# Six more products that nobody reads in the last group's part of TensorE's list

**Profiler page.** How to read it: one execution, slowest core, us unless ns; L and a number is a source line. 1 busy time by engine, 2 the same in 40 slices (tenths; PEclk the granted TensorE clock), 3 DMA queues, 4 the chain that set the end, 5 groups by cost and what they waited for, 6 DMA issues and landing times.

```text
span 341.7 us, 6292 instructions
## 1 busy us (share of the span) xinstructions
PE 308.8 (90%) x2354; PEld 230.4 (67%) x2354; DVE 258.6 (76%) x533; ACT 166.1 (49%) x347; POOL 110.6 (32%) x117
## 2 busy tenths in 40 slices
PE   7889798999999999899999999999999869966665
PEld 2668586788668858666887779677767527541534
DVE  4194795466569999977999969799996846499672
ACT  2685679467338527645756454548262130431111
POOL 5161763171191051148525210684300005120000
PEclk9999999999999999999999999999999965998988
DMA  7685500100025001003400001024000000000000
GB/s 213 219 305 184 209 2 2 33 1 2 2 82 133 1 2 33 0 2 104 114 2 0 3 0 34 0 91 128 0 0 34 0 0 0 3 0 0 0 32 31
DMA packets 9261, 17.07 MB, mean 50 GB/s; under 512 B 2192, under 2 KB 5520, under 8 KB 8720
## 3 DMA queue, kind: packets, MB, share of 16 engines
q1 hardware_dynamic: 9232, 16.68, 15.5%
HBM read 14.84 MB, written 1.84 MB: 49 GB/s over the span
## 4 chain that ended last, share of the span: by engine, by line
PE 55%; issue 21%; DVE 12%; ACT 6%; POOL 3%; POOLq 0%; DVEq 0%; ACTq 0%
PE bank L652 50%; PE bank L759 3%; PE bank L659 2%; DVE xm L1393 2%; DVE xr L1329 1%; DVE probs L1293 1%; ACT v_bd L1048 1%; ACT hT L990 1%; DVE stats L1234 1%; DVE probs L1282 1%; DVE row_max L1287 1%; POOL probs L1613 1%; POOL rstd L1592 1%; ACT probs L1058 1%; POOL xm L1630 1%
## 5 line engine op out<-in xcount | busy, mean ns | idle before, releaser
L652 PE MATMUL bank<-hT,W 128*128 128x256 f32 x224 | 52.7, 384 | 2.7 <-ACT hT L990 1.8
L652 PEld LDWEIGHTS bank<-hT,W 128*128 128x128 f32 x224 | 41.3, 190 | 11.6 <-ACT hT L990 6.4
L1430 DVE TENSOR_TENSOR_SCAN wkv<-dec,wkv 128x512 f32<-128x512 f32 x32 | 38.9, 1235 | 0.0
L652 PE MATMUL bank<-xm,W 128*128 128x256 f32 (+1 forms) x144 | 35.1, 387 | 0.0
L1630 POOL TENSOR_TENSOR xm<-xm,xe 128x512 f32<-128x512 f32 x20 | 24.4, 1239 | 30.8 <-DVE xm L1393 30.8
L652 PEld LDWEIGHTS bank<-xm,W 128*128 128x128 f32 (+1 forms) x144 | 25.6, 185 | 9.8 <-issue 5.6
L1613 POOL TENSOR_TENSOR probs<-probs,mask1b 128x512 f32<-128x512 f32 x16 | 21.5, 1370 | 31.6 <-DVE probs L1282 31.6
L1282 DVE TENSOR_TENSOR probs<-bank,mask 128x512 f32<-128x512 f32 x32 | 20.7, 683 | 12.5 <-PE bank L652 6.6
L652 PE MATMUL bank<-W,hidden 128*128 128x256 f32 x128 | 29.8, 381 | 0.0
L1587 POOL TENSOR_TENSOR rstd<-var_eps,minus_half 128x2 f32<-128x2 f32 x8 | 5.6, 694 | 72.8 <-DVE var_eps L1256 72.8
L652 PEld LDWEIGHTS bank<-W,hidden 128*128 128x128 f32 x128 | 23.9, 190 | 4.7 <-issue 0.8
(11 more groups left out here) (144 smaller groups left out, 600.4 us busy)
## 6 DMA issues: line engine op xcount, KB each, us to landing
wkv<-v_rows SPq DMA_DIRECT2D x18, 256.0 KB, 4.5
W<-weights_dram SPq DMA_DIRECT2D x1, 2048.0 KB, 7.6
W<-weights_dram SPq DMA_DIRECT2D x2, 1024.0 KB, 5.1
W<-weights_dram SPq DMA_DIRECT2D x1, 1280.0 KB, 7.6
x_in<-x_in_dram SPq DMA_DIRECT2D x4, 256.0 KB, 3.0
ctx_in<-ctxT_dram SPq DMA_DIRECT2D x4, 256.0 KB, 3.0
W<-weights_dram SPq DMA_DIRECT2D x1, 768.0 KB, 6.1
v_rows<-vT SPq DMA_DIRECT2D x3, 256.0 KB, 2.0
```

What stands on the lines that cost most here:

```text
L652: return nc.tensor.matmul(o, lhsT, rhs, start=start, stop=stop, **kw)
L1430: v.tensor_tensor_scan(line, lines(dec, n), line, 0.0, ALU.mult, ALU.add).then_inc(s_scanned, 1)
```

**Timings so far.**

- Median of 3 runs: 345.85 us (343.77 to 347.55)
- Time of the profiled execution: 343.6 us
- Its span: 341.7 us
- Mean granted TensorE clock: 0.968
- TensorE matmul busy: 308.8 us, 90%
- VectorE / ScalarE / GpSimd busy: 258.6 / 166.1 / 110.6 us
- Granted clock in each stretch of 2 us from 276 to 288 us: 0.50
- The same, 288 to 290 us, then 290 to 308 us: 0.69, then 1.00
- The same, 308 to 310, 310 to 312, 312 to 314 us: 0.93, 0.50, 0.72
- The same, 330 to 332, 332 to 334 us: 0.55, 0.60

**Computes.**

```
# layer 0 (x, ctx: 16 x 64 x 256; 16 heads of 16)
h  = layernorm(x);  x = x + attention(q(h), k(h), v(h), mask1) @ w_ao + b_ao
h  = layernorm(x);  x = x + attention(q(h), k(ctx), v(ctx), mask2) @ w_co + b_co
h  = layernorm(x);  x = x + gelu(h @ w1 + b1) @ w2 + b2
# layer 1 (RWKV-6; 32 heads of 8)
xa = ln(x);  sx = previous_token(xa) - xa
xxx = tanh((xa + sx * maa_x) @ maa_w1)                      # lora_in
xm = xa + sx * (maa_stack + xxx_f @ maa_w2_f), f = k,w,v,r,g  # mix
w  = exp(-exp(time_decay + tanh(xw @ td_w1) @ td_w2))
r, k, v = xr @ Wr.T, xk @ Wk.T, xv @ Wv.T                   # kvr
state = w * state + outer(k, v) per head; y = r @ state     # kv, scan, prod, wkv_sum
x  = x + (group_norm(y) * silu(xg @ Wg.T)) @ Wo.T
x  = x + sigmoid(xr2 @ Wfr.T) * (relu(xk2 @ Wfk.T)**2 @ Wfv.T)   # channel mixing
```

**Change tried.** The number of `warm` steps goes from 7 to 13. Six new ones stand in TensorE's list between `wkv_out.0.2` (group 2's output projection) and `wkv_sum.2.3`; the two old ones near the end are renumbered from 5 and 6 to 11 and 12. No other list changes.

```diff
-WARM_FIRST, WARM = 5, 7
+WARM_FIRST, WARM = 5, 13
...
-    heads_turn.0.2:7 mlp_up.3.3:4 mlp_down.1.3 mlp_down.2.3 y_turn.0.2:7 mlp_down.3.3 wkv_out.0.2:7 norm_turn.3.3:7
-    norm_turn.4.2:7 lora_in.0.3:3 mix.0.3:7642 mix.4.3:3 ffn_key.0.2:0 kvr.0.3:4 decay_in.0.3:6 kvr.1.3:7 spread.0.3:46
-    decay_out.0.3:7 spread.1.3:42 spread.2.3:61 spread.3.3:35 kvr.2.3:7 ffn_gate.0.2:6 gate_in.0.3:7 wkv_sum.0.3:5
-    wkv_sum.1.3 bonus.0.3:0 wkv_sum.2.3 wkv_sum.3.3 heads_turn.0.3:0 wkv_fold.0.3:57 ffn_value.0.2:6 y_turn.0.3:3
-    wkv_out.0.3 warm.5.0:6 norm_turn.4.3:6 warm.6.0:7 ffn_key_last.0.3:76 ffn_gate.0.3:5 ffn_value.0.3:67""",
+    heads_turn.0.2:7 mlp_up.3.3:4 mlp_down.1.3 mlp_down.2.3 y_turn.0.2:7 mlp_down.3.3 wkv_out.0.2:7 warm.5.0:1
+    norm_turn.3.3:7 warm.6.0:2 norm_turn.4.2:7 warm.7.0:3 lora_in.0.3:3 mix.0.3:7642 mix.4.3:3 ffn_key.0.2:0
+    kvr.0.3:4 decay_in.0.3:6 kvr.1.3:7 spread.0.3:46 decay_out.0.3:7 spread.1.3:42 spread.2.3:61 spread.3.3:35
+    kvr.2.3:7 warm.8.0:5 ffn_gate.0.2:6 warm.9.0:5 gate_in.0.3:7 wkv_sum.0.3:5 wkv_sum.1.3 warm.10.0:0 bonus.0.3:0
+    wkv_sum.2.3 wkv_sum.3.3 heads_turn.0.3:0 wkv_fold.0.3:57 ffn_value.0.2:6 y_turn.0.3:3 wkv_out.0.3 warm.11.0:6
+    norm_turn.4.3:6 warm.12.0:7 ffn_key_last.0.3:76 ffn_gate.0.3:5 ffn_value.0.3:67""",
```

More of the change, by code:

```diff
@@ L85 @@
     "pe": """
[L86 to L110, removed]
@@ L111 @@
-    mix.4.2:7 ffn_key.0.1:3 probs_turn.5.3:2 weigh.4.3:46 probs_turn.6.3:1 probs_turn.7.3:0 weigh.5.3 weigh.6.3 weigh.7.3
-    ffn_gate.0.1:7 attended_turn.1.3:6 bonus.0.2:4 attention_out.1.3:7 ffn_value.0.1:3 wkv_sum.0.2:7 gate_in.0.2:6
-    norm_turn.2.3:0 wkv_sum.1.2 mlp_up.0.3:1 mlp_up.1.3:0 mlp_up.2.3:2 wkv_sum.2.2 wkv_sum.3.2 mlp_down.0.3:3
-    heads_turn.0.2:7 mlp_up.3.3:4 mlp_down.1.3 mlp_down.2.3 y_turn.0.2:7 mlp_down.3.3 wkv_out.0.2:7 norm_turn.3.3:7
-    norm_turn.4.2:7 lora_in.0.3:3 mix.0.3:7642 mix.4.3:3 ffn_key.0.2:0 kvr.0.3:4 decay_in.0.3:6 kvr.1.3:7 spread.0.3:46
@@ L116 @@
-    decay_out.0.3:7 spread.1.3:42 spread.2.3:61 spread.3.3:35 kvr.2.3:7 ffn_gate.0.2:6 gate_in.0.3:7 wkv_sum.0.3:5
-    wkv_sum.1.3 bonus.0.3:0 wkv_sum.2.3 wkv_sum.3.3 heads_turn.0.3:0 wkv_fold.0.3:57 ffn_value.0.2:6 y_turn.0.3:3
-    wkv_out.0.3 warm.5.0:6 norm_turn.4.3:6 warm.6.0:7 ffn_key_last.0.3:76 ffn_gate.0.3:5 ffn_value.0.3:67""",
+    warm.0.0:0 warm.1.0:1 warm.2.0:0 warm.3.0:1 norm_turn.0.0:0 warm.4.0:1 key.0.0:2 query.0.0:1 norm_turn.0.1:0 scores.0.0:2345 scores_rest.0.0 key.0.1:0 value.0.0:3 probs_turn.0.0:0 query.0.1:4 probs_turn.1.0:0 weigh.0.0:35 weigh.1.0 probs_turn.2.0:0 probs_turn.3.0:4 weigh.2.0 weigh.3.0 scores.0.1:4021 scores_rest.0.1 attended_turn.0.0:5 key.1.0:3 attention_out.0.0:5 value.0.1:4 probs_turn.0.1:5 value.1.0:3 norm_turn.1.0:1 query.1.0:2 probs_turn.1.1:4 scores.1.0:1067 scores_rest.1.0 probs_turn.2.1:5 weigh.0.1:42 probs_turn.3.1:1 weigh.1.1 weigh.2.1 weigh.3.1 key.1.1:7 probs_turn.4.0:4 attended_turn.0.1:2 weigh.4.0:43 attention_out.0.1:1 probs_turn.5.0:2 probs_turn.6.0:6 probs_turn.7.0:0 weigh.5.0 weigh.6.0 weigh.7.0 attended_turn.1.0:7 norm_turn.1.1:3 attention_out.1.0:4 query.1.1:3 value.1.1:4 scores.1.1:3706 norm_turn.2.0:2 scores_rest.1.1 mlp_up.0.0:1 mlp_up.1.0:3 mlp_up.2.0:7 mlp_down.0.0:3 mlp_up.3.0:0 mlp_down.1.0 mlp_down.2.0 mlp_down.3.0 probs_turn.4.1:0 probs_turn.5.1:6 norm_turn.0.2:4 probs_turn.6.1:3 probs_turn.7.1:0 weigh.4.1:67 weigh.5.1 weigh.6.1 norm_turn.3.0:0 weigh.7.1 query.0.2:4 lora_in.0.0:0 attended_turn.1.1:7 mix.0.0:6312 mix.4.0:7 attention_out.1.1:0 kvr.0.0:1 decay_in.0.0:0 kvr.1.0:1 decay_out.0.0:0 spread.0.0:17 kvr.2.0:0 norm_turn.2.1:7 key.0.2:1 mlp_up.0.1:7 mlp_up.1.1:2 value.0.2:0 mlp_up.2.1:7 mlp_down.0.1:2 mlp_up.3.1:7 bonus.0.0:4 mlp_down.1.1 scores.0.2:0713 wkv_sum.0.0:6 wkv_sum.1.0 scores_rest.0.2 wkv_sum.2.0 wkv_sum.3.0 gate_in.0.0:0 heads_turn.0.0:1 key.1.2:6 mlp_down.2.1 value.1.2:3 probs_turn.0.2:7 mlp_down.3.1 y_turn.0.0:1 weigh.0.2:07 probs_turn.1.2:6 probs_turn.2.2:4 wkv_out.0.0:1 probs_turn.3.2:4 weigh.1.2 weigh.2.2 weigh.3.2 norm_turn.3.1:4 attended_turn.0.2:0 norm_turn.4.0:7 attention_out.0.2:4 lora_in.0.1:7 ffn_key.0.0:4 mix.0.1:7031 norm_turn.1.2:2 mix.4.1:6 query.1.2:7 kvr.0.1:2 scores.1.2:1730 scores_rest.1.2 decay_in.0.1:2 spread.0.1:14 decay_out.0.1:2 kvr.1.1:3 norm_turn.0.3:0 ffn_gate.0.0:2 probs_turn.4.2:3 kvr.2.1:0 probs_turn.5.2:1 ffn_value.0.0:4 probs_turn.6.2:3 probs_turn.7.2:6 weigh.4.2:17 weigh.5.2 weigh.6.2 weigh.7.2 key.0.3:0 attended_turn.1.2:7 query.0.3:1 attention_out.1.2:7 value.0.3:1 scores.0.3:7063 scores_rest.0.3 bonus.0.1:2 gate_in.0.1:1 norm_turn.2.2:6 wkv_sum.0.1:0 wkv_sum.1.1 mlp_up.0.2:6 probs_turn.0.3:2 mlp_up.1.2:7 mlp_up.2.2:5 mlp_down.0.2:7 mlp_up.3.2:5 wkv_sum.2.1 wkv_sum.3.1 mlp_down.1.2 heads_turn.0.1:0 mlp_down.2.2 mlp_down.3.2 probs_turn.1.3:5 probs_turn.2.3:1 probs_turn.3.3:3 weigh.0.3:27 weigh.1.3 weigh.2.3 weigh.3.3 y_turn.0.1:3 key.1.3:0 norm_turn.3.2:7 attended_turn.0.3:3 wkv_out.0.1:2 attention_out.0.3:3 lora_in.0.2:2 value.1.3:3 mix.0.2:2741 norm_turn.1.3:5 norm_turn.4.1:6 query.1.3:2 kvr.0.2:6 scores.1.3:2104 scores_rest.1.3 decay_in.0.2:6 spread.0.2:27 kvr.1.2:1 kvr.2.2:4 decay_out.0.2:2 probs_turn.4.3:4 mix.4.2:7 ffn_key.0.1:3 probs_turn.5.3:2 weigh.4.3:46 probs_turn.6.3:1 probs_turn.7.3:0 weigh.5.3 weigh.6.3 weigh.7.3 ffn_gate.0.1:7 attended_turn.1.3:6 bonus.0.2:4 attention_out.1.3:7 ffn_value.0.1:3 wkv_sum.0.2:7 gate_in.0.2:6 norm_turn.2.3:0 wkv_sum.1.2 mlp_up.0.3:1 mlp_up.1.3:0 mlp_up.2.3:2 wkv_sum.2.2 wkv_sum.3.2 mlp_down.0.3:3 heads_turn.0.2:7 mlp_up.3.3:4 mlp_down.1.3 mlp_down.2.3 y_turn.0.2:7 mlp_down.3.3 wkv_out.0.2:7 warm.5.0:1 norm_turn.3.3:7 warm.6.0:2 norm_turn.4.2:7 warm.7.0:3 lora_in.0.3:3 mix.0.3:7642 mix.4.3:3 ffn_key.0.2:0 kvr.0.3:4 decay_in.0.3:6 kvr.1.3:7 spread.0.3:46 decay_out.0.3:7 spread.1.3:42 spread.2.3:61 spread.3.3:35 kvr.2.3:7 warm.8.0:5 ffn_gate.0.2:6 warm.9.0:5 gate_in.0.3:7 wkv_sum.0.3:5 wkv_sum.1.3 warm.10.0:0 bonus.0.3:0 wkv_sum.2.3 wkv_sum.3.3 heads_turn.0.3:0 wkv_fold.0.3:57 ffn_value.0.2:6 y_turn.0.3:3 wkv_out.0.3 warm.11.0:6 norm_turn.4.3:6 warm.12.0:7 ffn_key_last.0.3:76 ffn_gate.0.3:5 ffn_value.0.3:67""",
```

**Outcome.** Change in run time: -1.5%.

The kernel with the six products took 338.86 us (median of 6 executions, 337.65 to 340.69), the kernel before 345.7 us beside it (6 executions, 342.32 to 347.55). The ratio is 0.9845, with a 95% interval of 0.9807 to 0.9883: faster by about 5.4 us (345.7 x 0.0155). The ratios compare fast executions alone, and the quotient of the two medians can differ from them: here it is 0.980, just outside the interval. The medians lie 6.8 us apart, and the interval spans 4.0 to 6.7 us, so the size of the gain is less certain than its direction. The profiled execution of after took 339.32 us, with a span of 337.4 us and a mean granted clock of 0.992.

The account below looks back on a forecast made before the run. A chain from group 3's norms through TensorE (lora_in, mix, kvr) to VectorE's recurrence was taken to set the end. Sum: 345.85 - 5.1 = 340.8 us, with 338.3 to 344.0 us eight times in ten.

Parts of the forecast that it names:

- The savings on the path: On TensorE before the recurrence, full clock was to save 1.9 us each in lora_in, mix and ffn_key.
- The sum: The three savings, less 0.2 to 0.5 us for the third product and its drain, start kvr about 5.1 us earlier.
- The worst case: Clock falls anyway, third product and drain delay lora_in 1.5 us, fourth's wait costs 1 us more: 348.5 us.
- The price of the first three products: Around the last norms: 1.02 us each, two fitting idle gaps, the third delaying lora_in by about 0.2 us.
- The later three cost nothing: Around the recurrence: the fourth waits nearly 3 us, but TensorE's 4.61 us idle before the second wkv_sum takes this up.
- The dip near 310 us as worth nothing: In the recurrence, the short clock dip may vanish, but VectorE sets the pace, so nothing was counted.
- The dip at 330 us stays: Near the kernel's end, the clock dip at 330 us was expected to remain; no saving was counted.

**Why the prediction was right.**

The cause is TensorE's clock. In the kernel before, TensorE idles 1.50 and 2.03 us on VectorE's norms of the last group; the granted clock then falls to 0.50 (1.2 GHz), and the three steps lora_in, mix and ffn_key, which stand on the path to the recurrence, run at that rate and take 12.06 us from the start of lora_in to the start of kvr. Three products whose results nobody reads, put around those two norms, keep it at 1.00 (2.4 GHz), and the same stretch takes 6.69 us. With those three alone the kernel took 340.47 us against 343.5 us of before, a ratio of 0.9875 (0.991 by the medians); with only the other three, which stand around the recurrence, 344.29 us, a ratio of 1.0003; with all six in place but 8 columns wide instead of 512, 343.4 us, a ratio of 0.9981, and the granted clock was 0.50 again as lora_in began. So it is the work that the products give TensorE that counts, and not the order or the waits.

The half clock also came and went where the change does nothing, so the two traces that hold 1.00 before the recurrence (all six, and the first three alone) could be lucky ones. The times speak against that. All ten executions of these two kernels took 337.65 to 341.68 us, and one with all six had a mean granted clock of 1.000 over its whole span, while none of 45 executions without the three full products, 25 of them of the kernel before, had a mean granted clock above 0.985 where it was measured, and 41 of them took 341.46 us or more (the shortest 339.91 us).

Step by step:

- **The savings on the path.** The forecast was 1.9 us each in lora_in, mix and ffn_key. The traces show 1.84, 1.79 and 1.74 us.
- **The sum.** Three times 1.9 us less 0.2 to 0.5 us is 5.2 to 5.5 us, and not the 5.1 us that were taken off. The traces show 5.21 us for this stage. (The worst case was added up loosely as well: 345.85 us with 1.5 and 1 us more is 348.4 us, not 348.5. Its condition, that the clock falls all the same, didn't come about: it stayed at 1.00 from 276 to 280 us.)
- **The price of the first three products.** Each took 1.02 us, as forecast, and two of them fit into the gaps. With the third, and the wait for its end, lora_in came 0.16 us later, a little less than the 0.2 to 0.5 us in the sum. That small figure is a net one: the transposes just ahead of it took 0.66 us at full clock instead of 1.10, so by an estimate from these rows the third product itself cost some 0.6 us (0.16 + 0.44), more than forecast.
- **The later three cost nothing.** This held. The fourth product waited 2.74 us for VectorE to finish the last kv step (the one that frees its bank), which the forecast had at nearly 3 us; TensorE's idle time before the second wkv_sum shrank from 4.61 to 0.45 us, and from kvr, the first step behind ffn_key, to heads_turn, the first behind the recurrence, it took 27.50 us in both traces. VectorE does set the pace there.
- **The dip near 310 us as worth nothing.** The forecast gave nothing for this short stretch of half clock in the recurrence. That held for the kernel before and not in general. With only the first three products the half clock there began at about 305 us and lasted to about 312 us, and heads_turn came 0.9 us later behind kvr (28.40 against 27.50 us). The later three took away the 4.61 us gap, and with them the clock stayed at 1.00. By the ratios, 0.9845 with all six and 0.9875 with the first three, their share can't be told from zero, as the intervals overlap; the medians, 338.86 and 340.47 us, would give them 1.6 us.
- **The dip at 330 us stays: this was wrong.** It was gone in the profiled execution with all six, where heads_turn to the last result took 21.41 us instead of 22.32. It was there, at 326 us, in the traces with the later three alone and with the small products, and at 322 us with the first three alone. From heads_turn on, TensorE did the same steps before and after, with the same waits of 1.75, 0.52 and 2.36 us, and yet the clock fell in one trace and not in the other. So no run here shows that the six products remove it, and the 0.91 us in the profiled execution may be luck.

The predicted 340.8 us and the measured 338.86 us lie 1.9 us apart. The ratio puts the gain at 5.4 us and the medians at 6.8 us, where 5.1 us were forecast. What makes up the difference isn't shown: the vanished dip at 330 us (0.91 us in the one trace) is one candidate, and the spread of the executions (before: 342.32 to 347.55 us) is as large as the whole gain. That the ratio's 5.4 us lies so near the forecast is in part luck.

The Trainium skill, page "TensorE: Matmul & The Clock Gate", section "Part 1: The HAM clock gate (the "warmup" mystery)", says that the lower clock is the default and that activity releases it. The kernels here agree: six products at full width held 1.00 where six of 8 columns left it at 0.50, each with the same number of instructions. The same section says that the number of matmuls at the lower clock at the start of one kernel differs from run to run. No kernel was traced twice here, so no run shows it directly. What the traces show is that the half clock before the recurrence lasted until past 288 us in the kernel before, and until about 281.5 us in the two kernels without the early work, though it took 4.20 us from norm_turn.3.3 to lora_in in all three.

**What to carry to other kernels.**

Where one engine must wait in a serial tail and the granted clock falls right after, look at what stands on the path behind the gap: here a stretch of 12.06 us at half clock took 6.69 us at full clock, and three products of 1.02 us around the gaps bought 5.21 us of that back. Such filler is nearly free where it fits into a wait that is there anyway, and it needs a bank that is free by then (the fourth product waited 2.74 us for its bank). It has to be real work, since the same instructions with 8 columns gave nothing measurable. Judge it over several executions, because one trace can show the mild case: the small products' trace took 339.91 us where their median was 343.4 us.

**What the runs showed of the hardware that I had not expected.**

- In the kernel before, the clock fell ahead of lora_in although no idle stretch of TensorE there was longer than 2.03 us. It fell after 1.50 us idle, a transpose step of 0.66 us, and 2.03 us idle.
- The same steps with the same waits don't always give the same clock. Behind the recurrence, from heads_turn on, TensorE idled 1.75, 0.52 and 2.36 us in the traces of before and after alike; the granted clock was then 0.55 from 330 to 332 us in before, and 1.00 at the same steps in after.
- The stretch at half clock isn't the same in each trace. In the traces of two kernels without the early work it ended before mix began at 281.8 us (first part of mix 1.15 us), and in the trace of before it went on past 288 us (2.09 us). In the kernel with the small products the fastest executions, at 339.91 us, stand 3.5 us below its middle ones at 343.4 us; that this is the same difference is inferred from its size.
- Half clock also turned up at 60 to 62 us in the profiled execution of after, in a part that the change doesn't touch, and all that followed up to the change came 1.75 us later. Two traces should be lined up at a common step just ahead of the change and not at zero.
